# Feed-forward begun inside the first attention's block, and the token loads moved into it

### What does this kernel compute?

```python
x = _layernorm(x + _L0_attn_ref(x, ...))   # 32 windows of 128 tokens, each attends to itself and both neighbours
# xn = layernorm(x)*ln_g + ln_b; qk, v = split(xn @ w_qkv.T); 8 heads of 64; out @ w_out.T
x = _layernorm(x + _L0_ffn_ref(x, ...))    # gelu(x @ w1 + b1) @ w2 + b2, 256 -> 1024 -> 256
x = _layernorm(x + _L1_attn_ref(x, ...))   # 16 heads of 16, all tokens
x = _layernorm(x + _L1_ffn_ref(x, ...))    # 4-bit blocks, gate, up, down
```

### What was edited?

The block that loaded tokens and weights is gone from the usual path. The attention's block itself loads tokens and weights, in another order: the first 8 tiles and the last one, the halves of the qkv weights, the rotation tables, and then the rest. Statistics are taken for nine tiles first and for the others on VectorE in the attention's first three steps; the inverse root of these is found on VectorE alone. The feed-forward becomes a class whose work is issued in the same block: its first weights are split, and chunk 0 is normalised and turned in the attention's last steps. Its first product is issued in two halves behind the two last weighings, into banks and rooms that the attention no longer uses. Gelu, the splitting of the hidden layer and the deviations follow there too. The last eight tiles' deviations are found after chunk 0's second product. The clearing of released semaphores moves to the block behind.

```diff
...
+def invert_root_alone(dve, d, inv_dev):
...
+    dve.wait_ge(step, 1)
+    dve.tensor_scalar(guess[:, :].bitcast(I32), var[:, :].bitcast(I32), 1, None, ALU.arith_shift_right).then_inc(step, 1)
+    dve.wait_ge(step, 2)
+    dve.tensor_scalar(guess[:, :].bitcast(I32), guess[:, :].bitcast(I32), -1.0, ROOT_GUESS, ALU.mult, ALU.add).then_inc(step, 1)
+    for n in range(ROOT_STEPS):
...
+        dve.tensor_tensor(found, err[:, :], guess[:, :], ALU.mult).then_inc(step, 1)
...
+        whole_qkv = weights[:, 0]
+        whole_out = weights[:, 1, 0, :].rearrange("p (k n) -> p k n", n=DIM)
...
+        first = deviation_buffers(nc, ctx, 'd0', FIRST_PLACES+1)
+        rest = deviation_buffers(nc, ctx, 'd0_rest', RING-1-FIRST_PLACES)
...
+        ffn = feed_forward_of(ctx, ((p_qk[:, :], p_v[:, :]), (p_turn[:, :, :].rearrange("p m q -> p (m q)"), p_scores[:, 0, :],
+                p_scores[:, 1, :]), (p_out[:, :, :, :].rearrange("p g f q -> p (g f q)"), p_totals[:, :])))
+        FIRST_HALF, SECOND_HALF = range(0, HIDDEN_TILES//2), range(HIDDEN_TILES//2, HIDDEN_TILES)
...
-            sp.dma_start(ident[:, :], D['ident']).then_inc(ident_loaded, 16)
-            sp.dma_start(gain[:, :], D['gain']).then_inc(scales_loaded, 16)
-            sp.dma_start(shift[:, :], D['shift']).then_inc(scales_loaded, 16)
+            x = D['x'].rearrange("(t p) d -> p t d", p=P)
+            w_qkv = D['w_qkv0'].rearrange("(k p) n -> p k n", p=P)
+            def load_tiles(n):
+                sp.dma_start(X[:, 4*n:4*n+4, :], x[:, 4*n:4*n+4, :]).then_inc(tiles_loaded[n], 16)
+            def load_turns(n):
+                sp.dma_start(turns[:, n%TURN_SLOTS, :, :], D['turned'][:, n]).then_inc(turns_loaded[n%TURN_SLOTS], 16)
+            load_tiles(0)
+            sp.dma_start(X[:, TILES+1, :], x[:, TILES-1, :]).then_inc(before_loaded, 16)
+            load_tiles(1)
+            sp.dma_start(ident[:, :], D['ident']).then_inc(tables_loaded, 16)
+            sp.dma_start(whole_qkv[:, :, 0:INNER], w_qkv[:, :, 0:INNER]).then_inc(qk_weights_loaded, 16)
+            sp.dma_start(whole_qkv[:, :, INNER:], w_qkv[:, :, INNER:]).then_inc(v_weights_loaded, 16)
+            for n in range(TURN_SLOTS): load_turns(n)
             sp.dma_start(seen[:, :, :, :], D['seen']).then_inc(masks_loaded, 16)
-            for n in range(RING):
-                if n >= TURN_SLOTS:
-
-                    sp.wait_ge(key_products, n-TURN_SLOTS+1)
-                    if is_window(n-TURN_SLOTS): sp.wait_ge(query_products, n-TURN_SLOTS)
-                sp.dma_start(turns[:, n%TURN_SLOTS, :, :], D['turned'][:, n]).then_inc(turns_loaded[n%TURN_SLOTS], 16)
+            for n in range(2, TILES//4): load_tiles(n)
+            sp.dma_start(X[:, TILES, :], x[:, 0, :]).then_inc(after_loaded, 16)
+            sp.dma_start(whole_out, D['w_out0_strips'].rearrange("(k p) n -> p k n", p=P)).then_inc(out_weights_loaded, 16)
+            for n in range(TURN_SLOTS, RING):
+                sp.wait_ge(key_products, n-TURN_SLOTS+1)
+                if is_window(n-TURN_SLOTS): sp.wait_ge(query_products, n-TURN_SLOTS)
+                load_turns(n)
+            sp.wait_ge(qk_weights_low, 1)
+            sp.wait_ge(v_weights_low, 1)
+            sp.wait_ge(out_weights_low, 1)
             load_next(sp)
...
+                if i == 1:
+                    pool.wait_ge(weights_high, 3)
+                    pool.tensor_tensor(out_low[:, :, :], whole_out, out_high[:, :, :].bitcast(F32),
+                            ALU.subtract).then_inc(out_weights_low, 1)
                 n = i+4
                 if is_position(n):
                     pool.wait_ge(whole_ready, n+1)
@@ -433,10 +473,12 @@
                     if n >= 3: pool.wait_ge(queries_turned, n-2)
                     for ins in add_halves(query_rows[:, n%2, :], 2): ins.then_inc(queries_added, 1)
                 if is_position(i): mask(i, 1)
+                if i == RING-3: ffn.split_first_weights(pool)
+            ffn.add_biases(pool)
...
+                if n == 0: pe.wait_ge(qk_weights_low, 1)
                 project(n, p_qk, 0, qk_ready)
             def project_v(n):
...
                 project(n, p_v, INNER, v_ready)
...
                 if is_position(i+3): project_v(i+3)
+                if i == RING-2:
+                    pe.wait_ge(key_products, RING)
+                    pe.wait_ge(query_products, WINDOWS)
+                    pe.wait_ge(v_stored, RING)
+                    ffn.turn(pe, 0)
                 if is_position(i): score(i, 2)
                 if is_window(i-3): project_out(i-3)
                 if is_position(i): score(i, 3)
@@ -548,10 +599,26 @@
                     total(i-2)
                     weigh(i-2)
                 if is_position(i+5): turn_x(i+5)
+                if i == RING-1:
+                    pe.wait_ge(keys_high_ready, RING)
+                    pe.wait_ge(keys_low_ready, RING)
+                    pe.wait_ge(queries_high_ready, WINDOWS)
+                    pe.wait_ge(queries_low_ready, WINDOWS)
+                    pe.wait_ge(exps, 4*RING)
+                    ffn.first_product(pe, 0, FIRST_HALF)
+                if i == RING: ffn.first_product(pe, 0, SECOND_HALF)
+            pe.wait_ge(divided, WINDOWS)
+            pe.wait_ge(totals_turned, WINDOWS)
+            ffn.multiply_rest(pe)
         @block.scalar
         def _(act):
-            take_root(act, deviation)
+            take_root(act, first)
+            for loaded, columns in ((qk_weights_loaded, slice(0, INNER)), (v_weights_loaded, slice(INNER, 2*INNER))):
+                act.wait_ge(loaded, 16)
+                act.copy(w_high[:, :, columns], whole_qkv[:, :, columns]).then_inc(weights_high, 1)
             def store_values(n):
                 act.wait_ge(v_ready, n+1)
@@ -603,13 +670,54 @@
                 if is_position(i+2): keys_part(i+2)
                 if is_position(i+3): store_values(i+3)
                 if is_position(i): exponentiate(i, 2)
+                if i == RING-2: ffn.round_x(act, 0)
                 if is_position(i): exponentiate(i, 3)
                 if is_window(i+2): queries_part(i+2)
+                if i == 0:
+                    act.wait_ge(out_weights_loaded, 16)
+                    act.copy(out_high[:, :, :], whole_out).then_inc(weights_high, 1)
+                if i == RING-3: ffn.round_weights(act, 0)
+                if i == RING: ffn.activate(act, 0, FIRST_HALF)
+            act.wait_ge(weighed, WINDOWS)
...
         def _(dve):
-            aggregate(dve, deviation, sums, moments, aggregated_before=AGGREGATED_EARLY)
-            invert_root(dve, deviation, inv_dev)
...
+                dve.bn_stats(sums[:, t, :], X[:, t, :]).then_inc(tiles_measured, 1)
+            FIRST = list(range(FIRST_PLACES))+[TILES+1]
+            REST = [range(8, 16), range(16, 24), range(24, TILES+1)]
+            for t in FIRST: measure(t)
+            dve.wait_ge(tiles_measured, len(FIRST))
+            for t in FIRST: ins = dve.bn_aggr(moments[:, t, :], sums[:, t, :])
+            ins.then_inc(first['aggregated'], 1)
+            dve.wait_ge(first['aggregated'], 1)
+            dve.tensor_scalar(first['var'][:, 0:FIRST_PLACES], moments[:, 0:FIRST_PLACES, 1], LN_EPS, None, ALU.add)
+            dve.tensor_scalar(first['var'][:, FIRST_PLACES:], moments[:, TILES+1:RING, 1], LN_EPS, None,
+                    ALU.add).then_inc(first['step'], 1)
+            invert_root(dve, first, ((0, FIRST_PLACES, inv_dev[:, 0:FIRST_PLACES]),
+                    (FIRST_PLACES, FIRST_PLACES+1, inv_dev[:, TILES+1:RING])))
+            def measure_rest(part):
+                for t in REST[part]: measure(t)
+                dve.wait_ge(tiles_measured, len(FIRST)+sum(map(len, REST[:part+1])))
+                for t in REST[part]: ins = dve.bn_aggr(moments[:, t, :], sums[:, t, :])
+                if part+1 < len(REST): return
+                ins.then_inc(rest['aggregated'], 1)
+                dve.wait_ge(rest['aggregated'], 1)
+                dve.tensor_scalar(rest['var'][:, :], moments[:, FIRST_PLACES:TILES+1, 1], LN_EPS, None,
+                        ALU.add).then_inc(rest['step'], 1)
+                invert_root_alone(dve, rest, inv_dev[:, FIRST_PLACES:TILES+1])
+            def split_weights():
+                dve.wait_ge(weights_high, 1)
+                dve.tensor_tensor(w_low[:, :, 0:INNER], whole_qkv[:, :, 0:INNER], w_high[:, :, 0:INNER].bitcast(F32),
+                        ALU.subtract).then_inc(qk_weights_low, 1)
             def normalise(n):
                 t = place_of(n)
...
                 if is_position(i+2): keys_part(i+2)
+                if i == RING:
+                    for m in FIRST_HALF[:-1]: ffn.split_hidden(dve, 0, m)
+                if i == RING+1:
+                    ffn.split_hidden(dve, 0, FIRST_HALF[-1])
+                    for m in SECOND_HALF: ffn.split_hidden(dve, 0, m)
                 if is_window(i-3): add_out(i-3)
                 if is_window(i+2): queries_part(i+2)
```

(142 more changed lines are left out.)

403 lines of the change are left out of this document (196 added, 207 removed).

### What did one profiled run look like?

One profiled execution on the slowest core, in us unless ns is written; L12 is line 12 of the kernel. 1 busy time (PEld: TensorE's weight loads), 2 busy tenths in 40 slices (PEclk: granted clock), 3 DMA queues, 4 the chain that ended last, 5 costly groups with the idle time before them and its releaser, 6 DMA issues. The chain is left out here.

```text
span 1054.6 us, 21680 instructions; the slowest of 8 cores (1049.7 to 1054.6 us)
## 1 busy us (share of the span) xinstructions
PE 925.4 (88%) x8683; PEld 693.4 (66%) x8683; DVE 612.5 (58%) x1268; ACT 601.2 (57%) x806; POOL 434.7 (41%) x494
## 2 busy tenths in 40 slices
PE   0567999999999999983899999969989999998593
PEld 0356888888888888872799999967842322334362
DVE  4755777777777777535556555359930071222584
ACT  1256666666666666523754444325479899896221
POOL 2446666666666666522201000014413278700141
PEclk9978999999999999986899999979999999999797
DMA  8200000000000030001000000004839755200000
GB/s 228 56 15 11 12 12 12 12 17 12 12 12 12 12 93 8 2 2 36 1 2 1 1 1 1 1 1 147 200 98 171 130 93 95 52 7 16 0 1 23
DMA packets 40060, 42.69 MB, mean 40 GB/s; under 512 B 10452, under 2 KB 33896, under 8 KB 39840
## 3 DMA queue, kind: packets, MB, share of 16 engines
q1 hardware_dynamic: 31088, 34.53, 13.5%
q0 software_dynamic: 8864, 6.70, 3.5%
HBM read 33.55 MB, written 7.60 MB: 39 GB/s over the span
## 5 line engine op out<-in xcount | busy, mean ns | idle before, releaser
L566 ACT ACTIVATE f_probs<-pf_scores 128x768 f32<-128x768 f32 (+2 forms) x136 | 105.3, 775 | 146.3 <-PE pf_scores L498 144.6
L2336 ACT ACTIVATE probs<-scores 128x1536 f32<-128x1536 f32 x126 | 175.5, 1444 | 17.1 <-PE scores L2280 9.3
L411 POOL TENSOR_TENSOR f_probs<-f_probs,seen 128x512 f32<-128x512 f32 x128 | 147.1, 1170 | 40.0 <-ACT f_probs L566 40.0
L498 PE MATMUL pf_scores<-queries_high,f_key_parts 128*128 128x384 f32 (+2 forms) x272 | 94.5, 349 | 17.4 <-DVE queries_low L660 10.7
L2302 PE MATMUL out_strips<-probs,V_all 128*32 128x512 f32 (+2 forms) x792 | 101.7, 582 | 0.0
L498 PE MATMUL pf_scores<-queries_low,f_key_parts 128*128 128x384 f32 (+2 forms) x272 | 91.2, 337 | 0.0
L521 PE MATMUL pf_out<-f_probs,f_values 128*32 128x128 f32 x3072 | 89.7, 273 | 0.0
L631 DVE TENSOR_TENSOR f_products<-pf_qk,f_turns 128x512 f32<-128x512 f32 x132 | 81.9, 682 | 13.1 <-PE pf_qk L451 13.1
L521 PEld LDWEIGHTS pf_out<-f_probs,f_values 128*32 128x32 f32 x3072 | 85.1, 110 | 5.7 <-issue 0.2
L1213 ACT ACTIVATE hidden<-p_h,b 128x512 f32<-128x512 f32 x64 | 44.1, 690 | 76.5 <-PE p_h L1166 75.0
L1242 DVE TENSOR_TENSOR h_low<-hidden,h_high 128x512 fp32r<-128x512 f32 x64 | 56.8, 890 | 46.6 <-ACT h_high L1216 45.8
(11 more groups left out here) (248 smaller groups left out, 2391.6 us busy)
## 6 DMA issues: line engine op xcount, KB each, us to landing
k_parts<-parts SPq DMA_DIRECT2D x16, 384.0 KB, 4.3
key_rows<-k_parts SPq DMA_DIRECT2D x48, 128.0 KB, 6.3
f_turns<-in_turned SPq DMA_DIRECT2D x34, 128.0 KB, 2.1
X<-in_x SPq DMA_DIRECT2D x8, 512.0 KB, 12.3
ffn_weights<-in_w SPq DMA_DIRECT2D x2, 1024.0 KB, 10.5
query_rows<-q_parts SPq DMA_DIRECT2D x24, 64.0 KB
w_qkv_whole<-in_w_qkv SPq DMA_DIRECT2D x1, 1024.0 KB, 15.1
key_rows<-in_kpos SPq DMA_DIRECT2D x8, 128.0 KB, 3.7
```

The costliest lines, as they stand in the source:

```text
L411: pool.tensor_tensor(met, met, seen[:, side, table:table+1, :].to_broadcast([P, 4, P]), ALU.mult).then_inc(masked, 1)
L498: mm = pe.matmul(p_scores[:, head, q], keys[:, n%3, pair, head, :], queries[:, pair, head].rearrange("p s q -> p (s q)")[:, q], start=m == ...
L566: act.activation(probs[:, n%4, 2*pair:2*pair+2, slots[0]:slots[-1]+1, :].rearrange("p h s q -> p h (s q)"), p_scores[:, :, slots[0]*P:(slo ...
L2336: act.activation(probs[:, n%4, 0:(end-first)*BANK], scores[:, n%2, 0:end-first, :].rearrange("p a b -> p (a b)"), ACT.Exp).then_inc(exps_d ...
```

### How long did it take before?

| what | us |
|---|---|
| median of 3 runs | 1057.94 (1056.73 to 1058.45) |
| the profiled execution: its own time | 1056.55 |
| the profiled execution: span of the slowest core | 1054.6 (other cores from 1049.7) |
| busy in that span: TensorE matmul / VectorE / ScalarE / GpSimd | 925.4 / 612.5 / 601.2 / 434.7 |
| TensorE busy from 100 to 400 us (middle of the first attention) | 299.15 of 300.00 |
| mean granted clock of TensorE | 0.957 on core 0 |

### What was expected?

TensorE was taken to bound the first attention, idle or nearly so only at both ends. Start 19-2 and end 30-6-3 = 21 sum to 38 us, so 1058-38 = 1020 us, range 1011 to 1031.

### Faster or slower?

The kernel now needs 2.6% less time.

| | before | after |
|---|---|---|
| median time, us | 1058.2 (1056.73 to 1058.95, 4 runs) | 1029.71 (1029.31 to 1033.32, 4 runs) |
| ratio, with its 95% interval | | 0.9742 (0.9728 to 0.9756) |
| span of the slowest core in the profiled execution, us | 1054.6 | 1027.5 |
| mean of the eight spans, us | 1052.6 | 1026.4 |
| TensorE matmul busy, us (share) | 925.4 (88%) | 924.2 (90%) |

A forecast was written before the change was run, and what follows sets the result against it.

The forecast's parts named there:

- The first projection starts 19 us earlier: Attention's start: with weights landing at about 12.5 us, the first projection starts at 17 to 18 us, not 36.87; 19 removed.
- VectorE's statistics fall mostly in its idle time, 2 us given back: Attention's first three steps: about 3 us more statistics each on VectorE and one chain, mostly in idle time; costs 2 us.
- 30 us between the attention's last product and the end of chunk 0's first product go: Attention's end: the 30 us from the last product at 481.29 to 511.31 are removed, before deductions.
- The tail grows by 6 us: Last weighings: of about 10 us of chunk 0's first product, some 5 fill idle time and 6 lengthen the tail.
- Splitting weights and finding deviations near step 31 delay by 3 us: Attention's late steps: this work delays the steps by about 3 us on GpSimd, ScalarE and VectorE.
- The strongest way to the other side (all steps stall, 1062 us): Early and late steps: VectorE and GpSimd additions stall each several us, TensorE's clock falls, no gain; 1062 us, slower 0.02.
- a slow start: Start of the attention, allowed for in the range: a ramp that stays bound by its own chains of waits.
- a low clock: Start of the attention, allowed for in the range: a low clock during the ramp; no separate size given.
- a tail paced by gelu: End of the attention, allowed for in the range: gelu on ScalarE, not TensorE, sets the pace.

### Why was the prediction right in direction and too large in size?

Forecast were 1020 us, from 1011 to 1031, and faster with 0.96; the kernel took 1029.7 us, 28.5 us less than before. That is inside the range, 1.3 us from its upper end. **The main cause:** TensorE's idle time at both ends of the first attention was filled. At the start, the first steps run while the rest of the tokens loads: with all statistics again ahead of the steps the kernel took 12.8 us more, and its first rotation (VectorE's first `f_products`, which follows the first projection) came at 42.0 us in place of 23.0. At the end, the feed-forward's first product runs between the last weighings: with all of chunk 0's work behind the last step, VectorE's first addition of the second product came 12.4 us later, and the kernel took some 14 us more, in a single run.

Forecast was 19 us at the start less 2 given back, and 30 at the end less 6 and 3. Term by term, by the traces' mean over eight cores, where "window 28" stands for the moment at which VectorE adds that window's result to the tokens (`X<-X,pf_x`):

- **The first projection starts 19 us earlier: 17.0 on core 0 (36.87 to 19.88), and 16.1 for the first rotation.** The mechanism was right, the estimate of 17 to 18 us for that start too early by 2. It left out what the splitting costs on the other engines. ScalarE had the high part of the first tokens ready at 16.21 us on core 0, but their low part, `x_low`, began on GpSimd only at 19.07, behind its splitting of the value weights. That took 3.12 us there beside VectorE's splitting of the other half. Where GpSimd was ahead, as on core 7, its splitting took 2.34 us, but VectorE was held up in its turn (1.45 us in place of 0.41 for a normalisation) and the projection began at 20.46. The second load of four tiles, now behind a single tile, came later too: VectorE began on it at 9.32 us on core 0, after 8.24 before.
- **VectorE's statistics fall mostly in its idle time, 2 us given back: 6.2.** This step failed. VectorE had some 14 us more work in three steps (the forecast counted 3 us in each and a chain) and is idle for a quarter of the middle of the attention, but the work stood between two links of the chain that feeds the projections, and VectorE's next `x_whole` (the tokens that ScalarE and GpSimd split for the next projection) moved back with it. With these statistics left out the stretch from the first rotation to window 1 fell from 78.9 to 73.8 us, so 5.1 of the 6.2 us are theirs. Idle time of an engine in a chain of waits is no free room.
- **30 us between the attention's last product and the end of chunk 0's first product go: 30.7.** Right in size. From window 32's addition to the second product's first addition it fell from 51.6 to 20.9 us.
- **The tail grows by 6 us: 5.1,** from window 29 to 32. Right.
- **Splitting weights and finding deviations near step 31 delay by 3 us: 8.3.** This step failed, and it was the largest miss. Two things add up in the stretch from window 28 to 29, which grew from 9.6 to 17.9 us; TensorE has a hole in it. GpSimd's subtraction of 4.5 us, the splitting of the feed-forward's first weights, held VectorE up for its whole length: an operation of 0.18 us took 4.47 beside it. With the subtraction cut to 16 of 1024 columns the stretch fell to 13.4 us. And the chain of 15 small operations that finds the deviations stands fully on the path: with it moved one step earlier as well, the stretch fell to 10.1 us, near the 9.6 before the change, while the steps before it grew by 3.2 us. TensorE stood idle for 6.03 us on core 0 meanwhile, and its granted clock from 440 to 450 us was 0.53, near its lower level of 1.2 GHz.
- **The strongest way to the other side (all steps stall, 1062 us)** did not come, and its 1062 us were no sum of terms. Its mechanism did come, in three early steps and one late one, and cost 14.5 us where 5 had been counted.

So 38 became 27 in the traces, up to the last addition of the second product: 3 us by the later first rotation, 4 by the first steps, and 4 (5.3 in the hole, about 1.6 won back in the two other terms) at the end. The range had been given for a slow start, a low clock or a tail paced by gelu; the largest loss, the hole, was none of these.

VectorE and GpSimd standing in each other's way is what the Trainium skill, "SBUF — State Buffer", section "SBUF: two separate sides", describes: the two share one pair of ports under an exclusive lock, and whichever starts first keeps it for its whole instruction, GpSimd's instruction against VectorE's in a 2-port mode or with two SBUF inputs. The trace agrees in both forms: 4.47 us for 0.18 with one operand in SBUF, and, with the subtraction moved behind the normalising, 3.87 us for 0.69 with two; they end 0.03 and 0.55 us behind GpSimd's subtraction. Whether the first ran in a 2-port mode cannot be read from the trace. And starts that lie close do not tell who wins: on core 2 GpSimd's splitting of the value weights is recorded 0.13 us ahead of VectorE's of the other half, yet it took 3.53 us and VectorE's its usual 1.22. The stall was to be read before the change as well, between the blocks:

```profile
489.90 4.49 POOL L1130 TENSOR_TENSOR w_low<-ffn_weights,w_high 128x2048 fp32r<-128x2048 f32 x1 [23.09 <-ACT w_high L1194]
490.01 5.50 DVE L1231 TENSOR_SCALAR normed<-X,moments_after,inv_dev 128x256 f32<-128x256 f32 x4
...
508.05 1.38 DVE L1231 TENSOR_SCALAR normed<-X,moments_after,inv_dev 128x256 f32<-128x256 f32 x4
```

The same four operations took 5.50 us beside GpSimd and 1.38 alone. The change took this stall of 4.1 us out with the 30 us, and put one of the same size in step 31.

What stays open: 1.1 of the 6.2 us in the first steps, and the 0.4 us more over the 27 steps of the middle. Why 4.9 us of the end's gain stay with chunk 0's work behind the last step was not taken apart. The gone barrier and the deviations of the last tiles, now found later, are candidates, and so is a shorter stall: on core 0 of that kernel GpSimd's subtraction ran earlier and held up one operation on 24 columns for 2.79 us (0.14 where nothing stood beside it), and the four normalisations took 1.38 us again, in place of 5.50. A placement of the subtraction that meets no VectorE operation was not tried.

### What carries over to other kernels?

Work moved into a pipeline's steps can cost up to its length if it stands in front of an operation that another engine waits for, whatever the share of idle time says. Here it was all of 3.2 us for the chain of small operations and 5.1 of some 14 us for the statistics. Look in the timeline for which row it is put ahead of. A long GpSimd subtraction on SBUF stopped VectorE's next `tensor_scalar` on SBUF, and its next subtraction with two SBUF operands, in each of the places where it stood with its full length: before moving such an instruction, list VectorE's rows in the microseconds beside it, and expect that moving it a little only changes which row stalls. To see what an overlap is worth, put the work back behind the loop; to see what a stall is worth, shorten the instruction that causes it.

### What was not expected of the hardware?

- VectorE's shift on 24 columns took 4.47 us beside a 4.54 us subtraction on GpSimd, and 0.18 us without it; moving the subtraction from 3.8 to 8.4 us behind window 28's addition gave back only 1.8 us of the stretch to window 29's, since a 0.69 us subtraction then took 3.87.
- Not every VectorE operation was held up. With chunk 0's work behind the last step, on core 0, VectorE's addition of a PSUM product (0.42 us), its statistics (0.43) and two aggregations (0.17 and 0.18) ran at their usual length beside the same subtraction, and only the `tensor_scalar` on 24 columns behind them stood, for 2.79 us.
- It goes both ways: GpSimd's subtraction over 1024 columns took 3.12 us on core 0 when VectorE's subtraction of the same shape (1.22 us) had begun 0.3 us before, and 2.34 us on core 7, where it came first; there a normalisation on VectorE took 1.45 us in place of 0.41 and ended 0.15 us behind it.
